# Which queue issues the rows of B in a fused Mamba and attention kernel

## The edit

The rows of B are issued by ScalarE's instruction stream, in each fourth step right behind the decay, and no longer by SyncE's. The two semaphores that are waited for, the buffers, the lead of four steps and all other transfers stay as they are.

```diff
--- before.py
+++ after.py
@@ -776,17 +776,6 @@
                 sp.wait_ge(tk_["X"], done(b, 4, s))
                 sp.dma_start(b_d[s % 2], xd[R_B:R_B + NS, :]).then_inc(s_bst, 16)
 
-            def core(b, r, seg):
-
-                to = ahead(b, r, BLEAD * J, seg)
-                if r % J or to is None:
-                    return
-                b, i = to[0], to[1] // J
-                wait_apart(sp, (s_bst, 16 * done(b, 4, i // NS)), (s_in, done(b, SLOTS, J * (i - BROWS) + J - 1)))
-                sp.dma_start(brow[:, i % BROWS, :],
-                             b_d[(i // NS) % 2, i % NS:i % NS + 1, :].partition_broadcast(P)
-                             .rearrange("p a t -> p (a t)")).then_inc(s_brow[i % BROWS], 16)
-
             def row(b, m0, m1):
                 return mod_d[bass.ds(b, 1), m0:m1, :].partition_broadcast(P).rearrange("p a m c -> p (a m) c")
 
@@ -847,7 +836,7 @@
                 sp.dma_start(token_tile(out, b, k), ft[:, k % 2, :]).then_inc(s_out[k % 2], 16)
 
             walk("SP", sp, {"x_ld": x_ld, "p_base": p_base, "g_ld": g_ld, "bl": bl, "yo": yo, "l_ld": l_ld,
-                      "w_ld": w_ld, "a_T": a_T, "FO": FO, "bs": b_store}, core, lambda: None)
+                      "w_ld": w_ld, "a_T": a_T, "FO": FO, "bs": b_store}, lambda *_: None, lambda: None)
             for q in range(2):
                 sp.wait_ge(s_out[q], 16 * B * NT // 2)
                 sp.wait_ge(s_hys[q], 16 * B * 4)
@@ -1269,8 +1258,20 @@
                 act.activation(wgt[:, g % GRING, :], hT[hbank(q)][:], ACT.Copy,
                                scale=ct[:, s % 2, q % J, i % NS:i % NS + 1]).then_inc(s_wgt, 1)
 
+            def fetch(b, r, seg):
+
+                to = ahead(b, r, BLEAD * J, seg)
+                if r % J or to is None:
+                    return
+                b, i = to[0], to[1] // J
+                wait_apart(act, (s_bst, 16 * done(b, 4, i // NS)), (s_in, done(b, SLOTS, J * (i - BROWS) + J - 1)))
+                act.dma_start(brow[:, i % BROWS, :],
+                             b_d[(i // NS) % 2, i % NS:i % NS + 1, :].partition_broadcast(P)
+                             .rearrange("p a t -> p (a t)")).then_inc(s_brow[i % BROWS], 16)
+
             def core(b, r, seg):
                 decay(b, r, seg)
+                fetch(b, r, seg)
                 if seg != "prologue" and (r - READ) % J in BACK and not (seg == "first" and r < READ):
                     weigh(b, r - READ)
```

## What the kernel has to compute

```python
def step(h, ins):
    dt_t, u_t, B_t, C_t = ins
    h = jnp.exp(dt_t[..., None] * A) * h + (dt_t * u_t)[..., None] * B_t[:, None, :]
    y_t = jnp.einsum('bdn,bn->bd', h, C_t)
    return (h, y_t)
...
_, ys = jax.lax.scan(step, h0, xs)
y = jnp.moveaxis(ys, 0, 1) + u * Dp
y = y * jax.nn.silu(z)
```

## Baseline

| what | value |
|---|---|
| median of 3 runs | 4877.92 us |
| the profiled execution's own time | 4878.47 us |
| its span in the profile | 4875.9 us |
| mean granted TensorE clock | 0.946 of full speed |
| TensorE matmul busy | 4251.6 us, 87% |
| VectorE busy | 4193.7 us, 86% |
| GpSimd busy | 3538.0 us, 73% |
| ScalarE busy | 2956.9 us, 61% |
| mean DMA rate | 48 GB/s |

### Profiler output for the unedited kernel

How to read it: one execution, slowest core, us unless ns; L and a number is a source line. 1 busy time by engine, 2 the same in 40 slices (tenths; PEclk the granted TensorE clock), 3 DMA queues, 4 the chain that set the end, 5 groups by cost and what they waited for, 6 DMA issues and landing times. The chain is left out here.

```text
span 4875.9 us, 72553 instructions
## 1 busy us (share of the span) xinstructions
PE 4251.6 (87%) x22704; PEld 3132.3 (64%) x22704; DVE 4193.7 (86%) x5936; ACT 2956.9 (61%) x5136; POOL 3538.0 (73%) x2993
## 2 busy tenths in 40 slices
PE   4777788998899888998889988999889988899786
PEld 1455456775677656776567756776567765677585
DVE  1888899988999889998899889998899988998941
ACT  3666665667655676566755676556765666656501
POOL 3767877688766897768876788678976688767611
PEclk7888899999999999999999999999999999999887
DMA  2111111111111111111111111111111111111100
GB/s 68 39 38 43 47 51 51 48 52 56 51 45 53 57 47 46 51 51 51 47 53 50 48 48 60 45 55 54 51 42 50 51 53 52 51 49 49 42 29 18
DMA packets 149157, 236.35 MB, mean 48 GB/s; under 512 B 19592, under 2 KB 70792, under 8 KB 147376
## 3 DMA queue, kind: packets, MB, share of 16 engines
q1 hardware_dynamic: 148784, 231.72, 15.2%
HBM read 205.40 MB, written 26.26 MB: 48 GB/s over the span
## 5 line engine op out<-in xcount | busy, mean ns | idle before, releaser
L1438 POOL TENSOR_TENSOR binp<-dub,brow 128x512 f32<-128x512 f32 x2048 | 2576.0, 1275 | 842.5 <-DVE hst L1660 689.1
L1289 ACT ACTIVATE dec<-dtb,aneg 128x512 f32<-128x512 f32 x2048 | 1398.3, 689 | 981.6 <-DVE hst L1660 973.9
L1067 PE MATMUL hT<-ident,hst 128*128 128x128 f32 x8192 | 1282.2, 286 | 355.0 <-DVE acc L1640 312.0
L1067 PEld LDWEIGHTS hT<-ident,hst 128*128 128x128 f32 x8192 | 983.2, 146 | 834.1 <-DVE hst L1660 451.6
L1660 DVE TENSOR_TENSOR_SCAN hst<-dec,carry,binp 128x512 f32<-128x512 f32 x1024 | 1288.1, 1271 | 151.4 <-ACT dec L1289 91.1
L1660 DVE TENSOR_TENSOR_SCAN hst<-dec,binp 128x512 f32<-128x512 f32 x1024 | 1225.9, 1210 | 178.3 <-ACT dec L1289 71.7
L1640 DVE SCALAR_TENSOR_TENSOR acc<-hT,ct,acc 128x512 f32<-128x512 f32 x1536 | 1115.5, 726 | 61.4 <-PE hT L1067 56.9
L1005 PE MATMUL side<-wexp,h2T 128*128 128x192 f32 x3800 | 709.1, 332 | 17.1 <-DVE bufh L1591 13.6
L1005 PEld LDWEIGHTS side<-wexp,h2T 128*128 128x128 f32 x3800 | 622.3, 193 | 51.6 <-DVE bufh L1591 27.8
L894 PE MATMUL side<-upad,cdiag 128*128 128x512 f32 x1024 | 478.5, 597 | 4.1 <-issue 3.1
L1269 ACT ACTIVATE wgt<-hT,ct 128x512 f32<-128x512 f32 x512 | 345.2, 674 | 23.6 <-PE hT L1067 23.1
(11 more groups left out here) (219 smaller groups left out, 4809.7 us busy)
## 6 DMA issues: line engine op xcount, KB each, us to landing
brow<-b_scratch SPq DMA_DIRECT2D x512, 256.0 KB, 3.2
wexp<-in_wqkv SPq DMA_DIRECT2D x64, 384.0 KB, 4.2
hyt<-partial_scratch SPq DMA_DIRECT2D x128, 128.0 KB, 2.9
bufx<-in_x SPq DMA_DIRECT2D x8, 1024.0 KB, 5.7
partial_scratch<-bufx SPq DMA_DIRECT2D x8, 1024.0 KB, 5.8
partial_scratch<-hyt SPq DMA_DIRECT2D x64, 128.0 KB, 1.8
wexp<-in_wo SPq DMA_DIRECT2D x8, 1024.0 KB, 5.9
out<-ft SPq DMA_DIRECT2D x64, 128.0 KB, 1.8
```

Source lines behind the costliest of these rows:

```text
L1067: mm = pe.transpose(hT[hbank(q)][:, j * P:(j + 1) * P], hst[:, i % 2, j, t * P:(t + 1) * P], ident[:])
L1289: act.activation(dec[r % DRING][:], dtb[:, s % 2, j, :], ACT.Exp, scale=aneg[s // 2][:, j, n:n + 1]).then_inc(s_dec, 1)
L1438: pool.tensor_tensor(binp[:, r % RING, :], dub[:, s % 2, j, :], brow[:, i % BROWS, :], ALU.mult)\
```

## Timing with the edit

The edit hardly moved the run time (-0.4%).

The changed kernel took 4859.11 us, the median of 5 runs (4854.89 to 4863.49), against 4880.62 us for the kernel before, the median of 5 runs (4876.69 to 4884.95). The ratio is 0.996, with a 95% interval of 0.9947 to 0.9973: faster by 0.4%, where the prediction's likeliest case was slower by 0.35%.

A forecast was written before the change was run, and what follows sets the result against it. No single engine was taken to bound the loop of 2048 scan steps, 2.20 us each on average. The terms summed as 4878 - 30 + 43 + 7 = 4898 us; the forecast was 4895 us, range 4835 to 4955.

The forecast's parts named there:

- likeliest case: Whole kernel: slower by over 0.2%, chance 0.50, against 0.29 for faster by over 0.2% and 0.21 for within 0.2%.
- What is removed: SyncE's in-order queue holds rows by other transfers' waits; of VectorE's 46 us of product waits, 30 us were taken as saved.
- What is added: ScalarE issues 512 rows at 0.42 us, 215 us; idle time absorbs most, a fifth, 43 us, is passed on.
- What moves: Rows issue later but arrive in time; GpSimd's lead shrinks from almost four steps to less than two, costing 7 us.
- That ScalarE would find its semaphores met: On ScalarE, the two semaphores awaited before each row's issue should already be met; no separate size given.
- The strongest way to the other side: VectorE's 46 us of waits vanish, the queue's other loads start earlier, ScalarE hides issues in idle time: about 4835 us.

## Looking back

### Why the prediction was wrong

The main cause of the outcome: in the kernel before, SyncE's queue stood once per sequence at a store whose data came five steps later than its place in the table, with two rows behind it. The change moves the rows off that queue and so past the hold. Moving only that store by five steps, with all rows still on SyncE's queue, took the kernel from 4873.9 to 4842.7 us, 31 us faster and more than the change brings. Against that, issuing the rows from ScalarE costs 14 us: with the store moved in both, 4842.7 us with the rows on SyncE's queue and 4856.65 us with them on ScalarE. Most of the 14 us is that each row then comes later: 12 us came back when each was sent one step sooner. 31 less 14 is 17 us; the change measured 21 us (4880.6 to 4859.1 us), which agrees within its interval (a ratio of 0.9947 to 0.9973 is 13 to 26 us).

- What is removed. The prediction took 30 us for late rows, out of 46 us of VectorE's waits for products. The size is right, by 31 us measured, but by luck: it was a guessed share of a sum, and that sum didn't move (103.9 to 109.3 us; with the store moved it was 103.2 us). The waits that counted, one before scan 36 in each sequence (2.35 us in sequence 4), had the releaser "issue" in the profile, a row that fell from 20.3 to 4.5 us. About a third of the gain came seven steps later (step 42 after step 35), where the TensorE clock had fallen to 0.50 after a short supply of work: four matmuls took 3.62 us there and 1.88 us in the changed kernel, and the one sequence in which the clock didn't fall lost nothing at that step. No run changed the clock alone; both parts went together when the store was moved.
- What is added: this is the step that failed. The prediction charged 512 issues at 0.42 us to ScalarE and passed on a fifth, 43 us. Adding 512 transfers that nothing reads to ScalarE, with the store moved and all rows left on SyncE's queue, cost 2.6 us (4842.7 to 4845.29 us, with overlapping ranges). The reason is in the timeline of ScalarE: a row was issued from 3326.38 to 3326.71 us while an ACTIVATE ran from 3326.23 to 3326.90 us. So it was with all 512 rows of the changed kernel: 166.9 of the 167.2 us of their issues overlap with an ACTIVATE or a table load. The issue ran beside the engine's arithmetic, not in its stead, and nearly all of it was hidden. With 3 in place of 43 the sum would have been 4858 us.
- What moves. The prediction took 7 us for rows that come later and the lead that GpSimd loses. Sending each row one step sooner, still from ScalarE and with the store moved, gave 12 us back (4856.65 to 4844.81 us). The mechanism was right and the term too small. The prediction also had each row arrive in time for its product; but GpSimd, which works ahead of the scans, waited for a row 294 times in the changed kernel, 36 times before. (Its 4.8 us for issue, transfer and product count the 0.32 us of the issue twice, as the 3.2 us start with it; with 4.5 us nothing changes.) To read the cost from the list of waits, 484 us instead of 148, would have been too large by far: most of these waits never reach VectorE, and the one followed here that did stood ahead of a crowded stretch of GpSimd.
- That ScalarE would find its semaphores met held: no wait for a row's semaphores appears among its waits, and its busy time (2956.9 to 2955.9 us) and its wait for scans (973.9 to 962.6 us) hardly moved.
- The range (4835 to 4955 us) held the time, 4859 us; the side was wrong, for the sum of the terms (4898 us) as for the forecast (4895 us). The strongest way to the other side named the vanished waits and hidden issues, and gave 4835 us. It was right in the hidden issues. The waits that it let vanish stayed (without the one at the start, 46.0 us before and 49.7 us after), and it left out the loss by late rows.

The Trainium skill's page "DMA: Bandwidth & Descriptors", section "Issuing engines are not separate DMA queues", says that transfers started from several engines run on the same 16 DMA engines, so that a second issuer saves only issue time. The time from the issue of a row to its landing agrees (3.2 us before, 3.1 us after). In this kernel what was saved was neither transfer time nor issue time but the time that a row stood behind another transfer's semaphore wait. The Trainium skill's page "Perfetto Trace Analysis", section "Per-instruction lifecycle: what the profiler-reported window actually captures", says that such a wait lies outside the time shown for an instruction. The trace agrees: the held store shows 0.32 us.

### What to carry to other kernels

A queue that issues transfers in order is as late as its worst wait, so look first for an entry that stands ahead of its data, and for what is behind it; moving that one entry can be worth more than a second queue. Price an issue on a computing engine by what the timeline shows beside it, not by its length times its count. When two kernels differ by less than a per cent, set the start of each step of one against the other: here two places per sequence held most of the gain, while the waits for rows and products, where one would look, had grown.

### What the runs showed of the hardware

- Issuing 512 broadcasts of one line from ScalarE was almost free here: 0.33 us each in the profile, 2.6 us in all for the kernel, as the issue overlaps with ScalarE's running work (166.9 of 167.2 us in the changed kernel).
- One late row cost twice. The stall of 2.35 us on VectorE left TensorE busy for 3.78 of 6 us, and the granted clock then stood at 0.50 in a stretch of 6 us and at 0.80 in the next. In the part from scan 36 to scan 52 of sequences 1 to 7 the clock was at its lower level for 34 us in the kernel before, and for none in the changed kernel and in the one with only the store moved.
- The profile's releaser of a wait for two semaphores can be the wrong one. A wait of 0.57 us was put down to a decay that had ended 1.8 us before the scan; the product had ended 0.1 us before it.
